# Moving row sums, negations and tile peaks between VectorE, ScalarE and GpSimd in an exact recurrence with an FFN

## The diff under test

1. In an exact step the scan of x's first half for step t + 1 moves to step t, after the first sum of h; ScalarE sums those rows beside the tanh. A few rows of x stay on VectorE (`VECTOR_ROWS`: 14 rows in all, before 20 with those of step 0).
2. `SCALAR_H_ROWS`: 43 rows of h in steps 1, 2 and 4 to 8 are summed by ScalarE.
3. In steps 5 to 8 GpSimd negates the prefixes of h.
4. Of the 48 tiles, 24 are no longer copied by ScalarE: VectorE takes the peak of two PSUM banks at once (`pair_peak`). The scale of the states is applied to the peaks instead of in the copy.
5. In `feed_forward` one product with Wx covers all own steps ahead of them, ScalarE converts the last third of `gs_int` (`late_gs`), and `o_peak(2)` and its share come before the own product with up.

```diff
+        DIRECT_PAIRS = {FIRST_TILE_STEP: 1, FIRST_TILE_STEP + 1: 3, FIRST_TILE_STEP + 2: 3, FIRST_TILE_STEP + 3: 3, PEAK_STEP: 2}
+        STAGED_TILES = {t: 6 for t in range(FIRST_TILE_STEP, PEAK_STEP)}
+        STAGED_SLOTS = {4: 0, 5: 1, 6: 2, 7: 3, 8: 4, 9: 5}
...
-        ROWS_BESIDE_GRID = (0, 0, 1, 2, 4)
-        VECTOR_ROWS = {1: 2, 3: 3, 4: 2, 9: 3, 10: 2}
+        SCALAR_H_ROWS = {1: 1, 2: 4, 4: 6, 5: 8, 6: 8, 7: 8, 8: 8}
+        POOL_NEGATES_H = range(FIRST_TILE_STEP + 1, PEAK_STEP + 1)
+        VECTOR_ROWS = {0: OWN // 2, 3: 1, 9: 3, 10: 2}
+        ROWS_IN_SLOT = {(0, 2): range(0, 3), (0, 3): range(3, 6)}
...
             weight_parts(H)
             pool.wait_ge(weights_ready[H], len(PARTS_OF_WEIGHTS))
+            negate(X, 0, 0)
             for t in range(EXACT):
-                negate(X, t, 0)
-                if t == 0:
+                if t:
+                    negate(X, t, 1)
+                else:
                     pool.wait_ge(x_ready, 2)
                 pool.wait_ge(prefix_ready[H], PARTS * (t + 1))
-                negate(X, t, 1)
                 if t == 0:
+                    negate(X, t, 1)
                     x_diagonal(1)
+                if t in POOL_NEGATES_H:
+                    for i in range(PARTS):
+                        negate(H, t, i)
...
+                if t + 1 < EXACT:
+                    negate(X, t + 1, 0)
...
+            def pair_for_vector(t, i):
+
+                if i:
+                    pe.wait_ge(direct_peaked, direct_before(t) + i)
+                elif t > FIRST_TILE_STEP:
+                    pe.wait_ge(y_copied, staged_before(t))
+                for e in range(2):
+                    tile(2 * direct_pair(t, i) + e)
+
+            def tile_for_scalar(t, i):
+
+                if i < 2:
+                    pe.wait_ge(direct_peaked, direct_before(t + 1))
+                else:
+                    pe.wait_ge(y_copied, staged_before(t) + i - 1)
+                tile(staged_tile(t, i))
...
+                if DIRECT_PAIRS.get(t, 0) > 1:
+                    pair_for_vector(t, 1)
                 keep_clock(t, 0)
...
                             keep_clock(t, 1)
+                            if DIRECT_PAIRS.get(t, 0) > 2:
+                                pair_for_vector(t, 2)
...
+            def fold_h_rows(u):
+
+                act.wait_ge(low_copied[H], G * (u + 1))
+                act.wait_ge(negated[H], PARTS * (u + 1))
+                for n in range(OWN - SCALAR_H_ROWS[u], OWN):
+                    row = links[H][:, n, 0:CHAIN - 1]
+                    nc.scalar.activation(row, row, ACT.Copy, accum_out=h_sums[:, n:n + 1]).then_inc(h_rows_summed, 1)
...
                 for g in range(G):
                     copy_grid(H, h_prod[:, g, :], g, t)
-                    if t:
-                        fold_x(t, ROWS_BESIDE_GRID[g], ROWS_BESIDE_GRID[g + 1])
...
-                    negate(H, t, i)
+                    if t not in POOL_NEGATES_H:
+                        negate(H, t, i)
...
-                if t:
-                    fold_x(t, ROWS_BESIDE_GRID[-1], OWN // 2)
                 slot = GRID_SLOT + 1
                 side_work(t, slot)
                 if t:
-                    fold_x(t, OWN // 2, OWN - VECTOR_ROWS.get(t, 0))
+                    fold_x(t, OWN // 2, OWN)
+                if t in SCALAR_H_ROWS:
+                    fold_h_rows(t)
...
+                        if more_x and (part, g) in ROWS_IN_SLOT:
+                            rows = ROWS_IN_SLOT[part, g]
+                            fold_x(t + 1, rows.start, min(rows.stop, first_x_rows(t + 1)))
...
                 if more_x:
                     make_x_odd(t + 1, 1)
+                    fold_x(t + 1, ROWS_IN_SLOT[0, 3].stop, first_x_rows(t + 1))
...
+            def pair_peak(t, i):
+
+                if i < DIRECT_PAIRS.get(t, 0):
+                    dve.wait_ge(y_ready, 2 * direct_pair(t, i) + 2)
+                    v.tensor_reduce(y_amax[:, :, TILE_STEPS + direct_before(t) + i], side_banks[:, :, :], AX.X, ALU.max,
+                                    apply_absolute_value=True).then_inc(direct_peaked, 1)
...
             for t in range(EXACT):
-                if t == FIRST_TILE_STEP:
-                    unbias_tokens(range(TOKEN_PARTS))
                 if t:
-                    prefix_sums(X, t, 0)
+                    prefix_sums(X, t, 1)
                 dve.wait_ge(quarters_ready, t + 1)
                 spread(v, H, t, h_quarters[:, :, first_rows], first_rows).then_inc(h_diag_ready, 1)
                 spread(v, H, t, h_quarters[:, :, late_rows], late_rows).then_inc(h_late_diag_ready, 1)
                 if t == 0:
                     dve.wait_ge(keep_ready, 1)
-                    prefix_sums(X, 0, 0)
-                prefix_sums(X, t, 1)
-                if t == 0:
+                    for i in range(PARTS):
+                        prefix_sums(X, 0, i)
                     input_pieces(slice(1, EXACT))
+                else:
+                    early_side(t)
+                    fold_x(t)
                 for i in range(PARTS):
                     prefix_sums(H, t, i)
                 if t == 0:
-                    fold_first_x()
-                early_side(t)
+                    fold_x(t)
                 late_side(t)
 
-                for i in range(PARTS):
-                    folded = op(fold_h(t, i))
+                folded = op(fold_h(t, 0))
+                if t + 1 < EXACT:
+                    prefix_sums(X, t + 1, 0)
+                pair_peak(t, 2)
+                if SCALAR_H_ROWS.get(t, 0) < OWN // 2:
+                    folded = op(fold_h(t, 1))
...
+            nc.tensor.matmul(z_own[:, 0:OWN_STEPS * OWN], wx[:, :],
+                             xT_own[:, EXACT:T, :].rearrange("p t n -> p (t n)"), start=True, stop=False,
+                             skip_group_check=True)
...
+                    if i >= FIRST_ROUNDED_STEP:
+                        late_gs(i - FIRST_ROUNDED_STEP)
...
-            gs_integers(2)
+            dve.wait_ge(late_gs_ready, NCH)
+            o_peak(2)
+            settle()
+            share(O, o_amax)
             dve.wait_ge(tile_copied, TILES)
             dve.wait_ge(own_gs_integers, 1)
             v.tensor_tensor(flat(own_product), flat(own_int["up"]), flat(own_int["gs"]), ALU.mult) \
                 .then_inc(own_product_ready, 1)
-            o_peak(2)
-            settle()
-            share(O, o_amax)
```

More of the change, by code:

```diff
@@ L95, in exact_and_plain, with direct_before, staged_before, direct_pair @@
             (PLAIN_PER_STEP * t + half_step, PLAIN_PER_STEP * (t + 1)))]
[L97 to L110, removed]
+        DIRECT_PAIRS = {FIRST_TILE_STEP: 1, FIRST_TILE_STEP + 1: 3, FIRST_TILE_STEP + 2: 3, FIRST_TILE_STEP + 3: 3, PEAK_STEP: 2}
+        STAGED_TILES = {t: 6 for t in range(FIRST_TILE_STEP, PEAK_STEP)}
+        STAGED_SLOTS = {4: 0, 5: 1, 6: 2, 7: 3, 8: 4, 9: 5}
+        PAIRS = sum(DIRECT_PAIRS.values()) + sum(STAGED_TILES.values()) // 2
+        def direct_before(t):
+            return sum(n for step, n in DIRECT_PAIRS.items() if step < t)
+        def staged_before(t):
+            return sum(n for step, n in STAGED_TILES.items() if step < t)
+        def direct_pair(t, i):
+            return direct_before(t) + staged_before(t) // 2 + i
+        def staged_tile(t, i):
+            return 2 * direct_pair(t, DIRECT_PAIRS[t]) + i
+        def tile_of(n):
+            return n % 2, n // 2 // NCH, n // 2 % NCH
         TILE_SLOTS = range(GRID_SLOT + 2, SLOTS_PER_STEP - 1)
@@ L142, in exact_and_plain @@
         h_quarters = h_prod[:, G - 1, :].rearrange("p (g n) -> p g n", g=G)
-        side = [psum(f"side{i}", [P, CH]) for i in range(SIDE_BANKS)]
+        side_banks = psum("side", [P, SIDE_BANKS, CH])
+        side = [side_banks[:, i, :] for i in range(SIDE_BANKS)]
         y_stage = gate[:, :].bitcast(F32).rearrange("p (i n) -> p i n", n=CH)
@@ L258, in minus_slots, with scalar_h_rows_before, first_x_rows, scalar_x_rows_before @@
             return links[c][:, :, :].rearrange("p n (k a) -> p n k a", a=3)[:, :, :, 2]
+        def scalar_h_rows_before(t):
+            return sum(n for step, n in SCALAR_H_ROWS.items() if step < t)
+        def first_x_rows(u):
+            return OWN // 2 - VECTOR_ROWS.get(u, 0)
+        def scalar_x_rows_before(u):
+            return sum(first_x_rows(step) + OWN // 2 for step in range(u))
+        def vector_x_rows_before(u):
+            return sum(n for step, n in VECTOR_ROWS.items() if step < u)
         def groups(bank):
@@ L458, in turn_weights, with tile @@
                 last.then_inc(w_turned, 1)
-            def tile(t, i):
-                j, m, c = tile_of(t, i)
-                n = tiles_before(t) + i
+            def tile(n):
+                j, m, c = tile_of(n)
                 if n == 0:
@@ L489, in side_work @@
                         gate_tile(n)
[L490 to L494, removed]
+                elif slot in STAGED_SLOTS:
```

(85 more changed lines are left out.)

33 lines of the change are left out of this document (18 added, 15 removed).

## What the kernel has to compute

```python
def cond(x, h0, Wx, Wh, b):                    # x: 128 x 32 x 128
    xw = einsum('ntd,dh->nth', x, Wx) + b
    def step(prev_h, xw_t):
        h = tanh(xw_t + prev_h @ Wh)
        return h, h
    return scan(step, h0, xw over t)            # 32 steps

def ffn(x, w_gate, w_up, w_down):              # 128 -> 384 -> 128
    x = act_qdq(x)                              # 16 bits, one scale: max|x| over the whole tensor
    up = act_qdq(x @ lpbq(w_up).T)              # lpbq: 4-bit weights in blocks of 32
    gate = act_qdq(x @ lpbq(w_gate).T)
    sig = fixed_qdq_u16(sigmoid(gate))
    gate = act_qdq(gate * sig)
    o = act_qdq(gate * up)
    return o @ lpbq(w_down).T

out = x + ffn(cond(x, cond_1024, Wx, Wh, b), w_gate, w_up, w_down)
```

## The kernel as it stood

| what | value |
|---|---|
| time, median of 3 | 444.5 us (443.83 to 446.73) |
| profiled execution, its own time | 444.54 us |
| its span, slowest of 8 cores | 442.7 us (cores 439.6 to 442.7) |
| VectorE (DVE) busy | 415.9 us, 94% |
| ScalarE (ACT) busy | 384.1 us, 87% |
| TensorE (PE) busy | 357.4 us, 81% |
| GpSimd (POOL) busy | 80.1 us, 18% |
| ScalarE, sum of one row of x (`fold_x`) | 549 ns, and 227 ns to read the sum |

### One profiled run, no edit

The page is one execution under the profiler, slowest core; times in us unless marked ns, Lnnn a source line. Parts: engine busy times, 40 slices in busy tenths (PEclk is TensorE's granted clock), DMA queues, the critical chain, the costliest instruction groups (busy, mean ns, idle before and its releaser), DMA issues. The chain is left out here.

```text
span 442.7 us, 5127 instructions; the slowest of 8 cores (439.6 to 442.7 us)
## 1 busy us (share of the span) xinstructions
PE 357.4 (81%) x1719; PEld 268.2 (61%) x1719; DVE 415.9 (94%) x607; ACT 384.1 (87%) x755; POOL 80.1 (18%) x66
## 2 busy tenths in 40 slices
PE   6747867956844687979979979979779869899896
PEld 5646756846744564756666666567376555676475
DVE  8999999899999988899999999999989899899974
ACT  9797796897798499998998999999989999996951
POOL 1670140140113140140140140131020110000000
PEclk9979895997885599989989989989979988999988
DMA  8500000000000000000000000000000000000000
GB/s 208 158 1 0 1 0 0 1 1 1 1 0 0 0 3 0 2 0 0 1 1 0 1 0 1 2 0 0 1 0 1 1 0 1 2 0 0 1 0 24
DMA packets 1898, 4.62 MB, mean 10 GB/s; under 512 B 464, under 2 KB 1104, under 8 KB 1744
## 3 DMA queue, kind: packets, MB, share of 16 engines
q1 hardware_dynamic: 1872, 4.30, 3.6%
HBM read 4.04 MB, written 0.26 MB: 10 GB/s over the span
## 5 line engine op out<-in xcount | busy, mean ns | idle before, releaser
L369 POOL TENSOR_SCALAR x_links<-x_links 128x1016 f32<-128x1016 f32 x22 | 35.0, 1591 | 253.7 <-DVE x_links L824 171.4
L601 ACT ACTIVATE x_links<-x_links 128x384 f32<-128x384 f32 x156 | 80.3, 549 | 0.0
L834 DVE TENSOR_REDUCE h_sums<-h_links 128x8 f32<-128x3064 f32 x22 | 72.5, 3335 | 2.6 <-ACT h_links L590 2.6
L437 PE MATMUL h_prod<-ones,bias_in 128*128 128x512 f32 x183 | 53.2, 448 | 19.3 <-ACT h_links L577 19.3
L437 PEld LDWEIGHTS h_prod<-ones,bias_in 128*128 128x128 f32 x183 | 39.4, 222 | 30.2 <-ACT h_links L577 21.7
L469 PE MATMUL side<-hs_all,wT 128*128 128x512 f32 x96 | 46.9, 597 | 5.6 <-ACT gate L634 5.6
L824 DVE TENSOR_TENSOR_SCAN x_links<-keep,x_grid_part 128x1024 f32<-128x1024 f32 x22 | 50.7, 2307 | 0.0
L824 DVE TENSOR_TENSOR_SCAN h_links<-keep,h_grid_part 128x1024 f32<-128x1024 f32 x22 | 48.9, 2266 | 0.0
L415 PE MATMUL x_prod<-x_diag,st_hh 128*128 128x256 f32 x88 | 36.3, 412 | 9.8 <-ACT x_grid_part L570 9.8
L577 ACT COPY x_links<-x_prod 128x512 f32<-128x512 f32 x44 | 37.8, 871 | 7.0 <-PE x_prod L415 6.2
L583 ACT ACTIVATE x_links<-x_links 128x512 int8<-128x512 uint8 x22 | 42.8, 1947 | 0.4
(11 more groups left out here) (205 smaller groups left out, 987.8 us busy)
## 6 DMA issues: line engine op xcount, KB each, us to landing
hs_all<-in_xT_all SPq DMA_DIRECT2D x1, 2048.0 KB, 11.0
gate<-in_w_ffn SPq DMA_DIRECT2D x1, 576.0 KB, 13.0
gate<-in_x_rep SPq DMA_DIRECT2D x1, 352.0 KB, 2.9
gate<-in_wx_rep SPq DMA_DIRECT2D x1, 256.0 KB, 3.7
gate<-in_wh_rep SPq DMA_DIRECT2D x1, 256.0 KB, 5.3
xT_own<-in_xT_own SPq DMA_DIRECT2D x1, 256.0 KB, 13.1
out<-o_sum SPq DMA_DIRECT2D x2, 128.0 KB, 1.7
wx<-in_wx SPq DMA_DIRECT2D x1, 64.0 KB, 4.3
```

The lines of the kernel that those rows point to most:

```text
L369: nc.gpsimd.tensor_scalar(minus_slots(c)[:, rows, 0:P - 1], prefix_slots(c)[:, rows, 0:P - 1], -1.0, 1.0, ALU.mult, ALU.mult).then_inc(neg ...
L437: nc.tensor.matmul(h_prod[:, 0, :], bias_in[:, :], ones[:, :], start=True, stop=True)
L601: nc.scalar.activation(row, row, ACT.Copy, accum_out=xw[:, u, n:n + 1]).then_inc(x_rows_summed, 1)
L834: return v.tensor_reduce(h_sums[:, rows], links[H][:, rows, 0:CHAIN - 1], AX.X, ALU.add)
```

## On the chip

Run time went up by 0.66%.

The changed kernel takes 448.23 us (median of 11 runs, 447.15 to 448.63) against 445.01 us before in the same measurement: a ratio of 1.0066, 95% interval 1.0049 to 1.0083. The forecast was 427 us, 418 to 437. Some executions, in which the cores of one die show a lower granted clock and take some per cent longer, are left out of all ratios here. On the slowest core VectorE was busy for 399.7 us, before 415.9: 16.2 us less, and the time did not follow.

A forecast was written before the change was run, and what follows sets the result against it. The prediction took VectorE to bound the exact steps (busy 35.10 of 35.80 us), with ScalarE close behind. From 444.5 us it took 14 for the steps and 3 for the last stage: 427.5, said as 427, range 418 to 437.

The forecast's parts named there:

- GpSimd nearly free: Middle exact step: GpSimd was taken as busy only 6.79 of 35.80 us, so it could take eight negations.
- 3 us for all new waits: Exact steps: 3 us taken off for TensorE's pairs behind VectorE's peaks and the earlier scan behind x's grid copies.
- the work that leaves VectorE: Exact steps: 17.9 us of row sums of h and about 2.5 us of x leave VectorE, together 20.4 us.
- equal prices for the peaks: Peaks of 48 tiles on VectorE: 26.3 us, with half read from PSUM in twelve reductions at the same price.
- no more than 0.78 us: ScalarE: price of each of 49 gained row sums, 38 us; less copies and negations, +8 us at most.
- the scan of x only moves: Exact steps: the scan of x's first half goes to an earlier step, with no change in VectorE's work.
- its way to a slower kernel: TensorE, in order, waits at tile pairs for VectorE: 3 us in each of ten steps, about 457 us; slower 0.03.
- the reason given for step 8: Step 8: ScalarE, with no tile copies to lose, gains about 3 us and holds back most of 4 us; 3.5 off.
- the last stage: After the exact steps: 2.35 us conversion leaves VectorE, 2.65 us wait is covered; of 5.0 us, 3 counted.

## Review

### Why the prediction was wrong

**The main cause of the longer time is GpSimd's order in step 8.** The forecast called GpSimd nearly free and took off 3 us for all new waits, naming TensorE's pairs of tiles and the earlier scan of x; a wait for GpSimd was not among them. The change lets ScalarE sum half of x's rows for the next step beside the tanh, and so needs their negated prefixes a step earlier. In step 8 that negation stood in GpSimd's queue behind the all-reduce of the peaks: 6.22 us without a recorded instruction ahead of the all-reduce, 6.89 us between it and the negation. ScalarE stood idle 10.2 us, TensorE had nothing to do and its granted clock fell to 0.50 (1.2 GHz), and step 9 took 38.3 us instead of 30.6. With that one negation moved to ScalarE, and nothing else, step 9 took 30.4 us and the kernel 441.7 us instead of 448.2: a ratio to the kernel before of 0.9926 in place of 1.0066. This single wait turned a gain of 0.7% into a loss of 0.7%. It is about a third of the 21 us between the forecast and the measured time; the rest follows.

**Wrong in size: the work that leaves VectorE.** The forecast had 20.4 us less work on VectorE in the exact steps, from 43 row sums of h, six of x and equal prices for the peaks. It was 13.3 us (busy 362.2 us before, 348.9 after, up to the end of step 10). The sums of h fell by 17.1 us (72.5 to 55.4), where 17.9 were counted, and those of x by 2.7, but the peaks cost 28.5 us where 26.3 were counted. The rest is a term that the forecast had at nothing: in steps 3 and 8 four small operations of VectorE took 1.16 to 2.15 us on the slowest core, where three of them take 0.12 to 0.17 us in other steps and the fourth, the scaling of the peaks, occurs once. Each ended within 0.04 us of the end of an operation of GpSimd. That is some 6 us in all, where the kernel before had 2.8 us of the kind. One of the four was tried: with the negation off GpSimd it took 0.13 us and not 1.16. For the other three the cause is not shown. On ScalarE a row sum was priced at no more than 0.78 us (549 and 227 ns); in the trace such rows start 0.51 us apart, as the read of one sum runs under the next row, and ScalarE's busy time over the whole kernel fell by 1.6 us, where up to 8 more were allowed. ScalarE did not become the limit in steps 5 to 7: busy 28.9 of 33.8 us.

**Wrong: that the scan of x only moves.** The forecast moved the scan of the first half of x at no cost but a share of the 3 us for new waits. In step 0 it stood ahead of the second sum of h and waited 4.96 us for copies of x, which with its own 2.29 us put the end of step 0's tanh from 46.3 to 53.3 us; only the 2.29 us came back, in step 10. This is no order that one exchange would mend. With ScalarE's copies put first, the wait was still 2.57 us, since ScalarE then waited for TensorE's products, step 1 took 1.6 us more, and the kernel 449.8 us. With x for step 1 treated as before the change (and the negation on ScalarE) step 0 was back at 45.9 us, but step 1 took 36.0 us and the kernel 440.0 us, where the negation alone gave 441.7; the ratios to the kernel before, 0.9904 and 0.9926, have intervals that overlap. On three cores with a granted clock of 0.93 over step 0 that step 1 took 34.4 us, on five with 0.81 to 0.85 it took 35.5 to 38.7. Why the clock differs there, and what would bring the whole wait back, stays open.

**Wrong in size: 3 us for all new waits.** In each of steps 5 to 7 the third pair of tiles came behind 18 clock-holding matmuls (4.28 us), and VectorE waited up to 1.94 us for it. With the pair ahead of them the three steps took 31.9, 32.2 and 32.2 us instead of 33.5, 33.8 and 33.8: 4.8 us. The forecast named this queue as its way to a slower kernel, at 3 us in each of ten steps; it was 1.6 us in each of three. Together the three places cost 7.7 us (step 9), about 5 (step 0) and 4.8 (steps 5 to 7), 17.5 us against the 3 that were taken off. Over all exact steps VectorE's idle time grew by 20.7 us, where 6.5 were allowed (3 for waits and 3.5 for step 8). With 13.3 us less work that makes the steps 7.4 us longer (378.3 to 385.7), where 20.4 less work and 6.5 us of waiting were to make them 14 shorter. About 3 us of the idle time lie in other places, which no run here took apart.

**Wrong: the reason given for step 8.** The forecast took off 3.5 us because ScalarE, with eight more rows to sum, would hold this step back. The step did not get shorter, 35.6 us against 34.7 before, but ScalarE was idle at its end. VectorE's own work in the step had fallen by only 0.6 us (34.2 to 33.6): the sum of eight rows left it (3.3 us), and in their place came the scaling of the peaks, 2.15 us for 128x2 values, and 1 us more for the operation beside GpSimd's negation; and VectorE waited 1.15 us for the all-reduced peaks. With the negation on ScalarE, which made ScalarE fuller, the step took 34.4 us.

**Right in the sum, in part by luck: the last stage.** 3 us were forecast and 3.5 us came: from the last exact step to the end the kernel took 60.0 us instead of 63.5. The peak now runs ahead of the own product, and the 2.65 us wait for the own integers is gone. But the size hangs on the clock. Over this stage the granted clock was 0.97 on every core of the changed kernel and 0.93 on six cores of the kernel before. The one core of the kernel before at 0.97 took 63.2 us, 3.0 to 3.3 more than the changed kernel; with the negation moved to ScalarE, four cores at 0.91 to 0.93 took 61.3 to 62.4 us, by their medians 1.6 less than the six cores before (63.3 to 64.2). TensorE runs 68 filler matmuls ahead of the down product, 8.71 us at a granted clock of 1.00 and 9.73 us at 0.81, and VectorE's wait for the product was 2.5 us in the one case and up to 4.4 us in the other. The kernel with only the third pair moved lost its 4.8 us in this stage: on its slowest core the stage took 65.4 us at a granted clock of 0.80, the median over its cores was 63.0 us, and its time was 448.1 us, no gain. Why its clock was lower there is not known.

**What the forecast was worth without these waits.** With the negation on ScalarE, x for step 1 as before and the pair ahead of the filler, the kernel took 435.6 us, a ratio of 0.9805 (0.9772 to 0.9839). So about 8 of the 17 us forecast are there once two of the three places are mended and the third in part.

### What to carry to other kernels

When a result is needed earlier than before, look at every queue that makes it and read what stands ahead of it in that queue: here a 1.6 us negation on an engine that was 78% idle cost 6.5 us of the kernel's time, because it had come to stand behind an all-reduce. Busy shares say nothing of this. Two rows of the kernel before do: the 14.55 us of slack that this negation had in step 8, and the 7.58 us without an instruction behind the other all-reduce. Price each new hand-over in every step in which it occurs, the first and the odd one too, and look at what stands behind fixed filler: in steps 5 to 7 it paid to place it behind the work that someone waits for.

### What the runs showed that I had not expected

- GpSimd spends 6 to 8 us without a recorded instruction on both sides of an all-reduce inside the exact steps: 6.22 us before and 6.89 us after it in step 8 of the changed kernel, 5.75 and 7.58 us in step 3 of the kernel before.
- Work given to GpSimd can lengthen work of VectorE: an operation of 128x2 values took 2.15 us and ended 0.03 us after one of GpSimd's, and one of 128x16 values took 1.16 us beside a negation on GpSimd and 0.13 us without it.
- A wait of ScalarE is paid twice: during the 10.2 us, with nothing to do, TensorE's granted clock fell to 0.50, and it was still at 0.50 when its next matmuls began.
- Row sums on ScalarE start 0.51 us apart, though one takes 0.51 us and the read of its sum 0.19 us more.
